# Threshold tiles of a graph-attention kernel: two of eight on GpSimd, six on ScalarE

**Profile.** How to read it: one execution, slowest core, us unless ns; L and a number is a source line. 1 busy time by engine, 2 the same in 40 slices (tenths; PEclk the granted TensorE clock), 3 DMA queues, 4 the chain that set the end, 5 groups by cost and what they waited for, 6 DMA issues and landing times. The chain is left out here.

```text
span 569.2 us, 15675 instructions
## 1 busy us (share of the span) xinstructions
PE 425.5 (75%) x6544; PEld 400.7 (70%) x6544; DVE 508.2 (89%) x990; ACT 497.2 (87%) x508; POOL 40.7 (7%) x39
## 2 busy tenths in 40 slices
PE   1929996499838996379964999359974899658850
PEld 1519896489738896369964898358974899658850
DVE  3396699989999899797999899898999989999997
ACT  2298899989799989989799997998979998999940
POOL 3100000100001100101001010011000110001001
PEclk9977998699968998679977999669996899879986
DMA  6836528225091515605165140912419132400021
GB/s 89 268 114 65 189 76 162 25 66 197 28 162 38 189 77 115 112 1 188 77 128 95 32 203 33 178 48 93 170 45 143 38 153 76 148 2 3 3 73 39
DMA packets 14395, 56.08 MB, mean 99 GB/s; under 512 B 1584, under 2 KB 1968, under 8 KB 10224
## 3 DMA queue, kind: packets, MB, share of 16 engines
q1 hardware_dynamic: 12144, 46.62, 22.2%
q0 software_dynamic: 2176, 8.39, 14.7%
HBM read 75.71 MB, written 4.46 MB: 141 GB/s over the span
## 5 line engine op out<-in xcount | busy, mean ns | idle before, releaser
L541 ACT ACTIVATE g<-s1bc,bigs 128x1024 fp8e4<-128x1024 f32 x433 | 452.9, 1138 | 0.0
L447 PE MATMUL acc<-xp,g 128*128 128x102 bf16 x4096 | 229.4, 222 | 92.0 <-DVE g L627 87.7
L447 PEld LDWEIGHTS acc<-xp,g 128*128 128x128 fp8e4 x4096 | 222.3, 104 | 95.1 <-issue 95.1
L627 DVE TENSOR_TENSOR g<-g,mask 128x2048 uint32<-128x2048 uint32 x64 | 146.0, 2281 | 0.0
L464 PEld LDWEIGHTS mps<-xp,mask 128*128 128x128 fp8e4 x1536 | 116.9, 101 | 8.6 <-issue 7.6
L464 PE MATMUL mps<-xp,mask 128*128 128x136 bf16 x1536 | 121.6, 241 | 1.5 <-DVE summ L646 1.5
L631 DVE TENSOR_REDUCE sumg<-acc 128x272 f32<-128x816 f32 x64 | 63.8, 997 | 1.6 <-PE acc L447 1.6
L341 POOL TENSOR_TENSOR rs<-var,minus_half 128x8 f32<-128x8 f32 x16 | 32.8, 2048 | 319.8 <-DVE var L787 200.1
L617 DVE TENSOR_SCALAR g<-s1bc,thr 128x1024 fp8e4<-128x1024 f32 x64 | 46.9, 744 | 5.9 <-issue 5.9
L390 PE MATMUL fps<-ident,xn 128*128 128x128 f32 x64 | 12.9, 368 | 25.8 <-DVE xn L672 25.8
L390 PEld LDWEIGHTS fps<-ident,xn 128*128 128x128 f32 x64 | 10.3, 191 | 26.8 <-issue 26.8
(11 more groups left out here) (70 smaller groups left out, 316.9 us busy)
## 6 DMA issues: line engine op xcount, KB each, us to landing
s1bc<-s_rows SPq DMA_DIRECT2D x32, 1024.0 KB, 5.3
adj<-in_adj_dram POOLq DMA_DIRECT2D x8, 1024.0 KB, 16.0
x_ln<-in_x_dram SPq DMA_DIRECT2D x8, 512.0 KB, 3.5
x_res<-in_x_dram SPq DMA_DIRECT2D x8, 512.0 KB, 3.4
out_dram<-x_res SPq DMA_DIRECT2D x7, 512.0 KB, 14.6
out_dram<-x_res SPq DMA_DIRECT2D x2, 256.0 KB, 2.0
s_rows<-sT SPq DMA_DIRECT2D x8, 32.0 KB
w_sb<-in_L_gnn_W_dram SPq DMA_DIRECT2D x1, 64.0 KB, 2.9
```

What stands on the lines that cost most here:

```text
L447: last = nc.tensor.matmul(acc[h % 2][:, t, 0:CP].rearrange("p (a c) -> p a c", a=PARTS), g8[:, h % NG, j, t * P:(t + 1) * P], xp16[p][:, j ...
L541: nc.scalar.activation(g8[:, h % NG, j, :], s1, ACT.Relu, bias=bigs2[p][:, j, h:h + 1], scale=BIG, saturate=False).then_inc(gen_act, 1)
L627: v.tensor_tensor(g[:, h % NG, :, :], g[:, h % NG, :, :], mask[p][:, :, :], ALU.bitwise_and).then_inc(g_done, 1)
```

**Old kernel.**

| | before |
|---|---|
| median of 3 runs | 568.34 us (568.11 to 569.8) |
| profiled execution: its time, its span | 570.95 us, 569.2 us |
| granted TensorE clock, mean | 0.879 |
| TensorE busy | 425.5 us (75%) |
| VectorE busy | 508.2 us (89%) |
| ScalarE busy | 497.2 us (87%) |
| GpSimd busy | 40.7 us (7%) |

**Reference program.**

```python
h = relu(layernorm(x))                       # [8, 1024, 128]
Wh = (h @ W).reshape(8, 1024, 8, 16)
s1 = einsum('bnhd,d->bnh', Wh, a1); s2 = einsum('bnhd,d->bnh', Wh, a2)
e = s1[:, :, None, :] + s2[:, None, :, :] + edge_emb[adj]
e = where(e > 0, e, 0.2 * e)
e = where(adj == 0, -1e9, e)
alpha = softmax(e, axis=2)
out = x + elu(layernorm(einsum('bijh,bjhd->bihd', alpha, Wh)) * gamma + beta)
```

**Change tried.** GpSimd makes the last two tiles of each head (but for heads 0 and 1 of the first graph) with `tensor_scalar` into unsigned bytes: 2^60 * s1 + 2^60 * s2, which saturates to 0 or 255. ScalarE makes the other six; VectorE makes none in middle graphs, and seven and two in the first and the last (before: 13 and 9). GpSimd works two heads ahead, as ScalarE does, and its inverse roots come between its tiles. `mask_g` and the reload of `s1bc` also wait for GpSimd's tiles. Two hooks in ScalarE's loop move to stay inside its shorter row of tiles.

```diff
@@ -50,9 +50,11 @@
     RHO_CAP = 100.0
 
 
-    FIRST = [0, 1, 3, 3, 2, 2, 1, 1]
-    MID = [1, 1, 1, 1, 0, 1, 1, 1]
-    LAST = [1, 1, 1, 1, 1, 0, 2, 2]
+    FIRST = [0, 1, 2, 2, 1, 1, 0, 0]
+    MID = [0] * H
+    LAST = [0, 0, 0, 0, 0, 0, 1, 1]
+    POOL_FIRST = [0, 0] + [2] * (H - 2)
+    POOL_MID = [2] * H
 
 
     SUM_CUTS = [0, 5, 7]
@@ -62,8 +64,11 @@
     def dve_tiles(b):
         return (FIRST if b == 0 else LAST if b == Bn - 1 else MID) if isinstance(b, int) else MID
 
+    def pool_tiles(b):
+        return POOL_FIRST if isinstance(b, int) and b == 0 else POOL_MID
+
     def act_tiles(b):
-        return [T - u for u in dve_tiles(b)]
+        return [T - u - q for u, q in zip(dve_tiles(b), pool_tiles(b))]
 
     def count(tiles, b, h):
 
@@ -145,6 +150,7 @@
         acc_flat = [a[:, :, :].rearrange("p t c -> p (t c)") for a in acc]
         mps_flat = mps[:, :, :].rearrange("p a c -> p (a c)")
         g8 = g[:, :, :, :].bitcast(FP8)
+        gu8 = g[:, :, :, :].bitcast(U8)
         mask8 = [m[:, :, :].bitcast(FP8) for m in mask]
         xp16 = [q[:, :, :, :, :].bitcast(BF16).rearrange("p t h a (c w) -> p t h a c w", w=2)[:, :, :, :, :, 1]
                 for q in xp]
@@ -204,6 +210,7 @@
 
         gen_act = sem("gen_act")
         gen_dve = sem("gen_dve")
+        gen_pool = sem("gen_pool")
         bcast_ps = sem("bcast_ps")
         g_done = sem("g_done")
         acc_done = sem("acc_done")
@@ -275,6 +282,8 @@
                         sp.wait_ge(gen_act, count(act_tiles, n - 1, 2 * q + 1))
                         settle(sp)
                         sp.wait_ge(gen_dve, count(dve_tiles, n - 1, 2 * q + 1))
+                        settle(sp)
+                        sp.wait_ge(gen_pool, count(pool_tiles, n - 1, 2 * q + 1))
                         settle(sp)
                     sp.dma_start(s1bc[:, 2 * q:2 * q + 2, :],
                                  s1_rows[p:p + 1, 2 * q:2 * q + 2, :].broadcast_to([P, 2, N])).then_inc(s1bc_ld[q], 16)
@@ -340,6 +349,19 @@
                 pool.wait_ge(var_done, n + 1)
                 pool.tensor_tensor(rs_[:, :], var_[:, :], minus_half[:, :], ALU.pow).then_inc(done, 1)
 
+            def gen(b, p, h):
+
+                if not pool_tiles(b)[h]:
+                    return
+                n = b * H + h
+                pool.wait_ge(s1bc_ld[h // 2], (b + 1) * 16)
+                pool.wait_ge(thr_done, (b + 1) * 2)
+                if not (b == 0 and h < NG):
+                    pool.wait_ge(acc_done, n - NG + 1)
+                for j in range(T - pool_tiles(b)[h], T):
+                    pool.tensor_scalar(gu8[:, h % NG, j, :], s1bc[:, h, :], BIG, bigs2[p][:, j, h:h + 1],
+                                       ALU.mult, ALU.add).then_inc(gen_pool, 1)
+
             pool.wait_ge(const_ld, 3 * 16)
             load_adj(0)
             pool.wait_ge(consts, CONSTS)
@@ -352,10 +374,15 @@
                     if is_zero(b):
                         pool.wait_ge(s1bc_ld[0], 16)
                     load_adj(b + 1)
-                if front and not is_zero(b):
-                    inverse_roots(b + 1, ln_var, var, rs, ln_rs)
-                if post:
-                    inverse_roots(b - 1, p_var, var2, rs2, p_rs)
+                for h in range(H):
+                    if h < H - 2:
+                        gen(b, p, h + 2)
+                    elif front:
+                        gen(b + 1, 1 - p, h + 2 - H)
+                    if h == 0 and front and b:
+                        inverse_roots(b + 1, ln_var, var, rs, ln_rs)
+                    if h == 2 and post:
+                        inverse_roots(b - 1, p_var, var2, rs2, p_rs)
 
             for b in range(Bn):
                 batch(b, b % 2, b < Bn - 1, b > 0)
@@ -534,7 +561,7 @@
                     act.wait_ge(acc_done, n - NG + 1)
                 settle(act)
                 s1 = acc_flat[h] if in_ps else s1bc[:, h, :]
-                for j in range(dve_tiles(b)[h], T):
+                for j in range(dve_tiles(b)[h], T - pool_tiles(b)[h]):
                     if between and j == at:
                         between()
                         settle(act)
@@ -585,9 +612,9 @@
                     at = T // 2
                     if front and h == 5:
                         step = lambda: exps(b + 1, 1 - p)
-                        at = T - 1 if is_zero(b) else 2
+                        at = T - 3 if is_zero(b) else 2
                     if h == 1:
-                        at = T - 1
+                        at = T - 3
                     if h < H - 2:
                         gen(b, p, h + 2, step, at)
                     elif front:
@@ -622,6 +649,8 @@
                 dve.wait_ge(gen_act, count(act_tiles, b, h))
                 if not is_zero(count(dve_tiles, b, h)):
                     dve.wait_ge(gen_dve, count(dve_tiles, b, h))
+                if not is_zero(count(pool_tiles, b, h)):
+                    dve.wait_ge(gen_pool, count(pool_tiles, b, h))
                 if h == 0:
                     dve.wait_ge(mask_done, (b + 1) * K)
                 v.tensor_tensor(g[:, h % NG, :, :], g[:, h % NG, :, :], mask[p][:, :, :], ALU.bitwise_and).then_inc(g_done, 1)
```

**Outcome.** Change in run time: +3.1%.

| | before | after |
|---|---|---|
| median | 568.23 us (4 runs beside the changed kernel) | 586.06 us (585.89 to 586.32, 4 runs) |
| ratio | | 1.0306 (95% interval 1.0271 to 1.034) |
| span of the profiled execution | 569.2 us | 584.2 us |
| TensorE, VectorE busy | 425.5, 508.2 us | 433.4, 508.4 us |
| ScalarE, GpSimd busy | 497.2, 40.7 us | 427.1, 244.4 us |

What follows compares the result with a forecast made beforehand. The prediction took VectorE and ScalarE to pace the middle graphs together, with room on TensorE. From 568.3 us it took 41 for VectorE's removed tiles and added 25 for GpSimd's interference: near 552 us, range 526 to 588 us.

Steps and rivals of the forecast that it cites:

- strongest way to the other side: Each GpSimd tile holds VectorE's mask or combining operation up for 0.5 us, 62 us against 41 saved; kernel near 589 us.
- VectorE paces the middle graphs, so its removed tiles come off the time: Middle graphs: VectorE and ScalarE pace together; VectorE's removed tiles, with first and last graphs, gain at most 41 us.
- the forecast's own 25 us of loss: VectorE held up by GpSimd tiles in all graphs: 31 us, partly hidden in VectorE's idle 4.9 us a period, leaving 25 us.
- The relief of ScalarE alone is worth nothing: Middle graphs: taking nine threshold tiles, some 10 us, from ScalarE can't shorten the period, since VectorE is as busy.
- A GpSimd tile takes 1.2 us: GpSimd's 16 tiles a graph: estimated 1.2 us each, at most 2.3 us, fitting into 67 us.
- VectorE loses 0.25 us to each of 124 tiles, mostly at the mask operations: VectorE's two-input operations, above all eight mask operations of 2281 ns, lose 0.25 us per GpSimd tile, 31 us in all.

**Why the prediction was wrong.**

The forecast was 552 us, faster; the time is 586 us. That lies inside its range of 526 to 588 us, but on the other side of the kernel before. It gave slower 0.34, and its "strongest way to the other side", 589 us, comes near by luck: it set 62 us lost at the mask and combining operations against 41 us won, where the runs show 30 us lost, most of it elsewhere, against 13 us won.

**The main cause of the outcome.** In each of six middle graphs GpSimd starts four of its tiles at the moment when VectorE writes the next graph's normalised input, because these tiles stand in its queue right behind the inverse roots for which VectorE waits. VectorE's eight short operations take 5.27 us instead of 2.14, and TensorE, whose transposes wait for them, restarts slower. With GpSimd's order changed so that two of these tiles ran ahead of the inverse roots and two behind the normalised input, and nothing else, the kernel took 563.4 instead of 586.1 us: the collision is worth 23 us. Four idle operations of the same size, put at this place into the kernel before, made 569.2 us into 594.0. The 23 us are 6 x 3.1 us from the first to the second mask operation of a graph (14.06 to 10.94 us) and 6 x 0.75 us from the third to the fourth (11.25 to 10.49 us).

**VectorE paces the middle graphs, so its removed tiles come off the time: wrong, and this is the step that failed most.** The forecast took 41 us off, the time of VectorE's removed tiles, since VectorE was busy for 62.6 of 67.5 us and TensorE for only 53.4. With GpSimd's tiles left out but for the first four, the rest of the change being kept, the kernel took 556.1 us against 569.2: the relief is worth 13 us. With 13 in place of 41 and the forecast's own 25 us of loss the sum would have been 580 us, already slower. A mean over the period hid the order within it. In the kernel before, TensorE works without a gap from the transposes of the normalised input to its matmuls for the seventh head of a graph. The row of one middle graph (window, length, busy us of TensorE, of its weight loads, of VectorE, ScalarE and GpSimd with counts, granted clock, DMA share, GB/s):

```profile
178.20:214.70 36.50, 36.50 (x587) 34.51 (x584) 34.74 (x78) 34.80 (x38) 1.67 (x1) 1.00 0.28 104
```

Five of VectorE's seven tiles of a graph lie in that stretch. TensorE has there, besides the 64 matmuls of each head, four groups of 48 mask-term matmuls and the scores of the next graph: 3.16 us for a head, 1.88 us for the scores by row, 3.72 us for a group of the mask term. VectorE stands idle until such a group is done (25.7 us in all before, 38.7 after). From the fourth to the fifth mask operation it took 8.6 us before and 8.5 after, with one tile less for VectorE. And in the second and fourth middle graph the way from the eighth mask operation to the next graph took 14.2 to 14.4 us before and 14.2 after, where the other graphs went from 11.3 to 10.0. Behind these two a round of the kernel's loop ends (two graphs a round); what ends last there no run took apart.

**The relief of ScalarE alone is worth nothing: not tested alone.** ScalarE lost 70 us of work, and no run took only that part.

**A GpSimd tile takes 1.2 us: right where VectorE does not hold it.** The median is 1.22 us, the mean of all 124 is 1.64. The Trainium skill, page "GPSIMD Engine Reference", section 4.1 "Engine selection", calls one-input elementwise work on GpSimd "roughly line-rate". By the 1.2 GHz of its section 1 "Specifications" that would be an estimate of 0.85 us for 1024 columns; the measured 1.11 us at the least lies above it, and the 3.3 to 4.2 us of tiles that met a long VectorE operation far above.

**VectorE loses 0.25 us to each of 124 tiles, mostly at the mask operations: the sum near by luck, the place wrong.** Between the kernel without GpSimd's tiles and the changed one VectorE's busy time grew by 32.0 us (476.4 to 508.4) and the kernel's time by 30 (556.1 to 586.1), near the 31 us that the forecast worked out, from a guess of 0.25 us, before it hid 6 of them. But the 64 mask operations grew from 146.0 to 149.1 us only, while the normalised input `xn` grew by 18.8 us. And the place decides: with the tiles kept apart from `xn` VectorE's busy time was still 16.8 us longer than without them (493.2), and the kernel only 7 us. The forecast had also misread its rows: GpSimd's inverse roots, a power on eight columns, took 2.73 us beside two long VectorE operations (1.29 us each), but the other power, of 1.67 us, did not run without a two-input operation beside it. Eight short ones ran there, and neither they nor the power grew:

```profile
261.27 2.19 DVE L792 SCALAR_TENSOR_TENSOR agg<-agg,mv,gam 128x128 f32<-128x128 f32 x8
```

So a power on eight columns said little about a tile of 1024. In the changed kernel the fourth mask operation of each middle graph came while a tile ran and took 2.67 us instead of 2.28; the next tile then took 3.03 us. A long operation was held once and held the next tile in its turn; the row of short ones was held again at every tile.

The Trainium skill, page "SBUF — State Buffer", section "Who interferes with whom", has a rule for this: VectorE in a two-port mode, or with two SBUF inputs against a GpSimd instruction that reads SBUF, and GpSimd lock each other out, and the one that starts first keeps the ports for its whole instruction. The traces agree for `xn`: single operations took up to 1144 ns, about one 1219 ns tile. Rewritten to read a second SBUF operand, the eight took 5.43 us instead of 5.27, and the kernel 587.4 us. By the recorded starts they do not agree for most mask operations: a tile that the profile starts at 207.09 us took 3.32 us, and the mask operation behind it, at 207.23 us, kept its 2.28 us. The tile still ran for 0.90 us after the mask operation's end, of the 1.11 us that the shortest tile takes, so it had done little before it; that it took the ports later than it is recorded to start would fit, but is not shown.

```profile
207.09 3.32 POOL L362 TENSOR_SCALAR g<-s1bc,bigs 128x1024 uint8<-128x1024 f32 x1 [2.30 <-PE acc L474]
...
207.23 2.28 DVE L656 TENSOR_TENSOR g<-g,mask 128x2048 uint32<-128x2048 uint32 x1
```

**What to carry to other kernels.**

Before work moves to GpSimd, look in its in-order queue for what releases each piece, and at what VectorE does at that moment. A piece queued behind an instruction that VectorE also waits for will start together with VectorE's next operations; if these are short and on the path, they pay for GpSimd's length, so put the piece ahead of that instruction or let it wait until VectorE is past. Value an engine's removed work by stage, too: it is worth little where another engine's chain ends last, here 13 us of 41.

**What the runs showed of the hardware.**

- A row of short VectorE operations takes turns with GpSimd. Eight operations of 128 columns, 2.14 us together, took 5.27 us beside four GpSimd tiles of 1.2 us: four of them kept 0.33 to 0.35 us and four took 1.07 to 1.14. A mask operation of 2.28 us grew by 0.05 us in the mean and by 0.39 at most, and GpSimd's tile stretched from 1.22 us to as much as 4.15.
- Instructions that compute nothing of use are not free on an idle engine: 24 of them, 4.8 us a graph on GpSimd, cost 25 us.
- TensorE ran at a lower clock after the longer wait. Busy us by engine with the granted clock (PEclk, a share of 2.4 GHz) for the transposes and for the mask-term matmuls after the change, and then the same matmuls in the kernel before:

```profile
180.00:182.00 2.00, 1.98 (x10) 1.92 (x11) 2.00 (x2) 0.00 (x0) 0.00 (x0) 0.50 0.00 0
181.80:186.70 4.90, 4.90 (x53) 4.90 (x52) 4.09 (x4) 4.64 (x7) 0.00 (x0) 0.65 0.02 5
```

```profile
178.10:181.90 3.80, 3.80 (x55) 3.79 (x54) 3.80 (x4) 3.80 (x5) 0.00 (x0) 1.00 0.02 4
```

  The clock of 0.50 is the lower level, 1.2 GHz. TensorE had been idle for 4.9 us before the first of these stretches, against 1.75 us before the transposes of the same graph in the kernel before. Another middle graph of the kernel before, with 3.10 us idle there, shows 0.59 and 5.10 us for its 48 matmuls, so this term differs from graph to graph: over the six middle graphs the 48 matmuls took 3.71 to 5.10 us before and 4.58 to 4.92 after, the transposes 1.09 to 1.97 us before and 1.96 to 1.97 after. It is the smaller part of the loss. Nor does the wait alone decide it: with the tiles kept apart TensorE was idle for 1.98 us there in one graph, and its 48 matmuls took 4.89 us.
